# Four tiles of a product-key layer: half of the heads as masked dense products on TensorE, half gathered and summed by products with diagonals

**Trace summary.** One profiled execution on the slowest core, in us unless ns is written; L12 is line 12 of the kernel. 1 busy time (PEld: TensorE's weight loads), 2 busy tenths in 40 slices (PEclk: granted clock), 3 DMA queues, 4 the chain that ended last, 5 costly groups with the idle time before them and its releaser, 6 DMA issues.

```text
span 5966.5 us, 76575 instructions
## 1 busy us (share of the span) xinstructions
PE 3775.7 (63%) x25402; PEld 3217.5 (54%) x25402; DVE 3497.7 (59%) x8650; ACT 1703.9 (29%) x4234; POOL 3899.5 (65%) x4102
## 2 busy tenths in 40 slices
PE   7885888588765877577766776587768775111100
PEld 6774677467655666466655665466656665100000
DVE  0005462866657664866667655766677655866562
ACT  3332333133322332133323332233323332000000
POOL 0000576577777777777767777777777777777775
PEclk8886888688876877687877877687868776555555
DMA  3120343233332333333322333333332332111111
GB/s 105 63 89 24 116 126 115 87 86 104 100 103 93 111 111 105 99 109 110 110 85 70 111 106 104 102 108 111 110 99 65 107 108 65 53 53 53 53 53 40
DMA packets 299868, 540.15 MB, mean 91 GB/s; under 512 B 162465, under 2 KB 221745, under 8 KB 292193
## 3 DMA queue, kind: packets, MB, share of 16 engines
q0 software_dynamic: 131072, 268.70, 15.8%
q1 hardware_dynamic: 168416, 266.61, 13.7%
HBM read 481.90 MB, written 53.10 MB: 90 GB/s over the span
## 4 chain that ended last, share of the span: by engine, by line
POOL 32%; PE 24%; DVE 20%; issue 17%; DMA 4%; ACT 3%; SPq 0%; DVEq 0%; POOLq 0%; ACTq 0%
POOL arena L1284 32%; PE bank L499 5%; PE bank L457 4%; DVE arena L1198 4%; PE bank L430 3%; ACT arena L712 2%; PE bank L531 2%; DMA arena<-in_kvtab,arena 2%; DVE arena L1200 2%; PE bank L546 2%; DVE arena L1116 1%; DVE arena L1125 1%; DVE arena L1119 1%; PE bank L483 1%; DVE arena L1122 1%
## 5 line engine op out<-in xcount | busy, mean ns | idle before, releaser
L1284 POOL DMA_INDIRECT arena<-in_kvtab,arena x4096 | 3898.9, 952 | 2028.9 <-issue 1240.9
L712 ACT ACTIVATE arena<-bank 128x512 f32<-128x512 f32 (+12 forms) x3640 | 1386.5, 418 | 3663.3 <-PE bank L661 1158.2
L1198 DVE TENSOR_TENSOR arena<-arena,bank 128x2048 f32<-128x2048 f32 x256 | 584.1, 2282 | 670.8 <-DMA arena<-in_kvtab,arena 657.6
L1200 DVE TENSOR_REDUCE arena<-arena 128x128 f32<-128x2048 f32 x256 | 935.6, 3655 | 39.4 <-DVE arena L1198 3.0
L430 PE MATMUL bank<-arena 128*64 128x48 f32 x9216 | 814.3, 272 | 41.2 <-ACT arena L712 41.2
L430 PEld LDWEIGHTS bank<-arena 128*64 128x64 f32 x9216 | 796.7, 166 | 79.2 <-issue 78.6
L661 PE MATMUL bank<-arena 128*128 128x128 f32 x128 | 33.9, 418 | 1176.1 <-DVE arena L1200 1176.1
L661 PEld LDWEIGHTS bank<-arena 128*128 128x128 f32 x128 | 22.4, 212 | 1189.9 <-issue 1189.8
L499 PE MATMUL bank<-arena 96*128 96x256 f32 x2048 | 547.0, 418 | 57.1 <-DVE arena L1000 43.8
L499 PEld LDWEIGHTS bank<-arena 96*128 96x128 f32 x2048 | 411.5, 209 | 133.2 <-DVE arena L1000 37.5
L546 PE MATMUL bank<-arena 128*128 128x48 f32 x3072 | 429.4, 310 | 0.0
(11 more groups left out here) (149 smaller groups left out, 3986.9 us busy)
## 6 DMA issues: line engine op xcount, KB each, us to landing
arena<-in_fwt SPq DMA_DIRECT2D x32, 4608.0 KB
arena<-in_kvtab,arena POOLq DMA_INDIRECT x4096
modes_mixed<-arena SPq DMA_DIRECT2D x192, 192.0 KB
arena<-modes_mixed SPq DMA_DIRECT2D x96, 384.0 KB
modes_relu<-arena SPq DMA_DIRECT2D x48, 288.0 KB, 2.6
arena<-modes_relu SPq DMA_DIRECT2D x48, 288.0 KB
arena<-in_w1bd SPq DMA_DIRECT2D x32, 128.0 KB
arena<-in_w2bd SPq DMA_DIRECT2D x24, 64.0 KB
```

Of the source, the lines that this page charges most:

```text
L712: return A_(o, i, f, **kw)
L1198: V.tensor_tensor(kv3, kv3, w[:, h, :].unsqueeze(2).to_broadcast([128, TOPK, 128]), ALU.mult).then_inc(s["bch"], 1)
L1200: V.tensor_reduce(KVs.rearrange("p (c h d) -> p c h d", c=2, h=H)[:, :, h, :], kv.rearrange("p (k c d) -> p c d k", k=TOPK, c=2), AX.X, AL ...
L1284: nc.gpsimd.indirect_dma_start(KV[:, (h % 4) * 2048 + j * 128:(h % 4) * 2048 + j * 128 + 128], None, T["kvtab"], bass.IndirectOffsetOnAxis ...
```

**Old kernel.**

| what | value |
|---|---|
| median of 3 runs | 5936.02 us (5923.79 to 5945.43) |
| the profiled execution: its own time, its span | 5968.27 us, 5966.5 us |
| PE busy in the span | 3775.7 us, 63% |
| PEld (weight loads) busy | 3217.5 us, 54% |
| DVE busy | 3497.7 us, 59% |
| ACT busy | 1703.9 us, 29% |
| POOL busy | 3899.5 us, 65% |
| mean granted TensorE clock | 0.739 |

**Task.**

```python
q = (x @ Wq).reshape(b, n, HEADS, DIM) * DIM ** (-0.5)          # 8 heads, 64 wide
kv_scores, indices = _pk(x, Wq_pk, pk_keys)                     # 16 of 64 x 64 pairs for each token and head
ind = indices + offsets[None, None, :, None]
k = jnp.einsum('bnhk,bnhkd->bnhd', kv_scores, keys_table[ind])
v = jnp.einsum('bnhk,bnhkd->bnhd', kv_scores, values_table[ind])
sim = jnp.einsum('bihd,bjhd->bhij', q, k)
attn = jax.nn.softmax(jnp.where(causal, sim, neg), axis=-1)
out = jnp.einsum('bhij,bjhd->bhid', attn, v)
```

**Change tried.** Tiles 28 to 31 leave the common path. For heads 0 to 3 GpSimd still gathers 16 rows each. Their weighted sum is made on TensorE: ScalarE scales the identity matrix by a column of weights (`diagonal`), and 16 products of such diagonals with gathered rows are added in PSUM (`rows`). For heads 4 to 7 nothing is gathered: the tables of these heads, 8 MB, are loaded whole. In 32 steps a tile TensorE forms 512 of a head's 4,096 pair sums by a product with a 0/1 matrix (`pairs`), ScalarE takes their exponentials (`powers_of`), VectorE zeroes those below the token's threshold (`mask`), TensorE transposes the 512 columns (`flip`), ScalarE copies them out, and TensorE multiplies them with 512 rows of the table (`collect`). The threshold lies midway between the 16th and the 17th best sum, so VectorE also finds a 17th (`ranks`). Softmax sums are divided out when a head is kept (`keep_head`). The attention of the tile before, the lists of the tile behind and the masks are woven together in program order (`dense`); `PACE` gives the declared time of other VectorE work between two masks.

In the diff `STEPS` is 32 and `ND` is 4; all new buffers lie over the tower's weights.

```diff
+GH = 4
+WH = H - GH
+J0 = BP - 4
+SEG = NK * NK // 512
+STEPS = WH * SEG
...
+                else:
+                    if c == CH - 1:
+                        held(sp, "h_d", CH)
+                        sp.dma_start(Sel, T["pairs"]).then_inc(s["sel_in"], 16)
+                        for y in range(WH):
+                            if y == WH - 1:
+                                held(sp, "h1ok", CH)
+                            sp.dma_start(Tab[y], T["kvwide"][y]).then_inc(s["tab_in"], 16)
...
+            def pack(f):
+                held(pe, "fr_se", f + 1)
+                for y in range(WH):
+                    for ax in range(2):
+                        o = ax * 512 + (GH + y) * 64
+                        last = mm(FB[0][64 * ax:64 * ax + 64, y * 128:y * 128 + 128], sim[:, o:o + 64], ident, start=True, stop=True)
+                last.then_inc(s["st_p"], 1)
+            def pairs(t):
+                n, y, q = t // STEPS, t % STEPS // SEG, t % SEG
+                if t == 0:
+                    pe.wait_ge(s["sel_in"], 16)
+                if t % STEPS == 0:
+                    held(pe, "st_e", n + 1)
+                if t >= 2:
+                    pe.wait_ge(s["dw"], t - 1)
+                mm(TB[t % 2][:, :], simT[n % 2][:, y * 128:y * 128 + 128], Sel[:, q * 512:q * 512 + 512], start=True, stop=True).then_inc(s["dz"], 1)
+            def flip(t):
+                pe.wait_ge(s["dw"], t + 1)
+                if t >= 1:
+                    pe.wait_ge(s["dv"], t)
+                for k in range(4):
+                    last = tr(RB[0][:, k * 128:k * 128 + 128], EB[t % 3][:, k * 128:k * 128 + 128], ident)
+                last.then_inc(s["dt"], 1)
+            def collect(t):
+                y, q = t % STEPS // SEG, t % SEG
+                head = t // SEG
+                if t == 0:
+                    pe.wait_ge(s["tab_in"], 16 * WH)
+                if q == 0 and head >= 1:
+                    pe.wait_ge(s["od"], head)
+                    pe.wait_ge(s["og"], head)
+                pe.wait_ge(s["dv"], t + 1)
+                for k in range(4):
+                    last = mm(PB[:, 0:128], WT[t % 2][:, k * 128:k * 128 + 128],
+                              Tab[y][:, (4 * q + k) * 128:(4 * q + k) * 128 + 128], start=(q == 0 and k == 0), stop=(q == SEG - 1 and k == 3))
+                last.then_inc(s["dc"], 1)
+            def rows(n, h):
+                head = GH * n + h
+                held(pe, slot[h], 512 * J0 + 256 * (n + 1))
+                for z in range(2):
+                    pe.wait_ge(s["dg"], 2 * head + z + 1)
+                    for j in range(8):
+                        o = h * 2048 + (8 * z + j) * 128
+                        last = mm(PB[:, 128:256], DG[z][:, j * 128:j * 128 + 128], KV[:, o:o + 128],
+                                  start=(z == 0 and j == 0), stop=(z == 1 and j == 7))
+                    last.then_inc(s["hd"], 1)
+            def dense():
+                pe.wait_ge(s["fr_qe"], J0 + 1)
+                pack(J0)
+                pairs(0)
+                pairs(1)
+                for t in range(ND * STEPS):
+                    n, q = t // STEPS, t % STEPS
+                    g = J0 + n
+                    old, nxt = (g - 1, (g - 1) % 2), g + 1
+                    flip(t)
+                    if t + 2 < ND * STEPS:
+                        pairs(t + 2)
+                    if t >= 1:
+                        collect(t - 1)
+                    if t >= 1 and q % SEG == 0:
+                        rows((t - 1) // STEPS, (t - 1) % STEPS // SEG)
+                    if nxt < BP:
+                        if q == 0:
+                            turn(nxt, nxt % 2, 0, 0)
+                        if q == 1:
+                            pe.wait_ge(s["fr_hT"], nxt + 1)
+                            pe.wait_ge(s["res_d"], g)
+                            if n == 0:
+                                pe.wait_ge(s["bch"], BCH * J0)
+                            look()
+                        if q == 2:
+                            pack(nxt)
+                        if q == 6:
+                            pe.wait_ge(s["kt_e"], g)
+                            ask()
+                    if q == 4:
+                        last_keys(*old)
+                    if q == 5:
+                        scores(*old)
+                    for m, stage in ((19, weights_t), (20, values), (21, out_t), (22, out_proj)):
+                        if q == m:
+                            stage(*old)
+                collect(ND * STEPS - 1)
+                rows(ND - 1, GH - 1)
+                for stage in (last_keys, scores, weights_t, values, out_t, out_proj):
+                    stage(BP - 1, 1)
...
+            def powers_of(t):
+                n, y = t // STEPS, t % STEPS // SEG
+                act.wait_ge(s["dz"], t + 1)
+                if t % STEPS == 0:
+                    act.wait_ge(s["thr"], n + 1)
+                if t >= 3:
+                    act.wait_ge(s["dt"], t - 2)
+                o = (n % 2) * WH + y
+                cp(EB[t % 3], TB[t % 2][:, :], ACT.Exp, bias=nb[:, o:o + 1]).then_inc(s["dx"], 1)
+            def flip(t):
+                act.wait_ge(s["dt"], t + 1)
+                if t >= 2:
+                    act.wait_ge(s["dc"], t - 1)
+                cp(WT[t % 2], RB[0][:, :]).then_inc(s["dv"], 1)
+            def diagonal(n, h, j):
+                g, head, z = J0 + n, GH * n + h, j // 8
+                if j % 8 == 0 and head >= 1:
+                    act.wait_ge(s["hd"], 2 * head - 1 + z)
+                if h == 0 and j == 0:
+                    act.wait_ge(s["fexp"], g + 1)
+                o = (g % 2) * 128 + h * TOPK + j
+                last = cp(DG[z][:, (j % 8) * 128:(j % 8) * 128 + 128], ident, scale=wt[:, o:o + 1])
+                if j % 8 == 7:
+                    last.then_inc(s["dg"], 1)
...
+            def dense():
+                weigh(J0, J0 % 2)
+                pack(J0)
+                powers_of(0)
+                powers_of(1)
+                for t in range(ND * STEPS):
+                    n, q = t // STEPS, t % STEPS
+                    g = J0 + n
+                    old, nxt = (g - 1, (g - 1) % 2), g + 1
+                    flip(t)
+                    if t + 2 < ND * STEPS:
+                        powers_of(t + 2)
+                    for j in range(2):
+                        diagonal(n, q // SEG, 2 * (q % SEG) + j)
+                    if q % SEG == 0 and t > 0:
+                        keep_head((t - 1) // STEPS, GH + (t - 1) % STEPS // SEG)
+                        keep_head((t - 1) // STEPS, (t - 1) % STEPS // SEG)
+                    if nxt < BP:
+                        if q == 0:
+                            take(nxt, nxt % 2, nxt - (BP - TC), CH)
+                            turn(nxt, nxt % 2, 0, 0)
+                        if q == 1:
+                            look(nxt)
+                        if q == 2:
+                            pack(nxt)
+                        if q == 6:
+                            ask(nxt, nxt % 2)
+                        if q == 25:
+                            weigh(nxt, nxt % 2)
+                    for m, stage in ((4, keys), (14, powers), (19, weights_t), (20, values), (21, out_t), (29, root)):
+                        if q == m:
+                            stage(*old)
...
+            woven, due, cap, links = [0], [0.0], [0], [0]
+            def mask(t):
+                n, y = t // STEPS, t % STEPS // SEG
+                o = (n % 2) * WH + y
+                held(dve, "dx", t + 1)
+                V.scalar_tensor_tensor(EB[t % 3], TB[t % 2][:, :], th[:, o:o + 1], EB[t % 3], ALU.is_ge, ALU.mult).then_inc(s["dw"], 1)
+                woven[0] += 1
+            def upto(t):
+                while woven[0] < min(t, ND * STEPS):
+                    mask(woven[0])
+            def weave(us):
+                due[0] += us
+                if due[0] >= PACE:
+                    due[0] -= PACE
+                    if woven[0] < cap[0]:
+                        mask(woven[0])
+            def chain(ins, us):
+                ins.then_inc(s["tch"], 1)
+                links[0] += 1
+                weave(us)
+                held(dve, "tch", links[0])
...
+            def wide_ranks(f):
+                held(dve, "fr_se", f + 1)
+                ranks(simv, Av, Iv, LISTED, DENSE, S17v, f - J0 + 1)
+            def wide_lists(f):
+                wide_candidates(f)
+                wide_rows(f)
+            def wide_candidates(f):
+                k = f % 2
+                V.tensor_copy(Ifv[:, 0:GH], Iv[:, 0:GH])
+                chain(V.tensor_scalar(Ifv[:, H:H + GH], Iv[:, H:H + GH], float(NK), None, ALU.mult), 0.4)
...
+                ranks(candv, Vv, posv, [*range(GH)], [*range(GH, H)], C17v)
+                V.tensor_copy(pos_r, posu[:, 0:GH * TOPK])
+                chain(V.tensor_copy(best, Vv[:, :, 0]), 0.5)
+                low, nx = t17[:, 0:WH], t17[:, WH:2 * WH]
```

(224 more changed lines are left out.)

27 lines of the change are left out of this document (18 added, 9 removed).

**Effect.** Change in run time: -3.7%.

The kernel after took 5737.51 us (median of 4 runs, 5698.03 to 5744.71) against 5940.73 us before (median of 4 runs). The ratio of the runs is 0.9631 with a 95% interval of 0.9595 to 0.9667, faster by 3.7%; the two medians are 203 us apart, which is 3.4% and inside that interval. The span of the profiled execution was 5737.6 us, 229 us under the span before, which belonged to an execution slower than its median.

The account below looks back on a forecast made before the run. Gathers bound the last four tiles, then TensorE would: 5298 + 4 x 120 + 35 = 5813 us against 5966.5, 154 us less. It predicted 5780 us, range 5710 to 5875.

Parts of the forecast that it names:

- The main cause: Last four tiles: gathers set the time, 128 a tile at 1.24 us, 159 us; the change leaves 64, 80 us.
- VectorE's freed time: Changed tiles: VectorE has one 0.69 us mask a step beside some 50 us a tile of own work, staying below TensorE.
- the new limit: Changed tiles: TensorE becomes the limit at 120 us a tile; ScalarE, VectorE and the gathers stay below it.
- The price of a step: Each of 32 dense steps a tile: 16 x 0.24 + 2 x 0.95 = 5.8 us on TensorE at clock 0.50.
- The clock: TensorE in the changed tiles: granted clock 0.91 when kept busy, making 103 us a tile at full clock 113 us.
- The pauses: TensorE in the changed tiles: 7 us a tile of bubbles where VectorE's long operations delay a mask.
- The sum: Whole kernel: 5298 + 4 x 120 + 35 = 5813 us against 5966.5, so 154 us less.
- The start: Dense steps start where tile 27's sums end, near 5298 us.
- the last attention: End of the kernel, after the four changed tiles: 35 us.
- The way to the other side: Changed tiles: waits break up TensorE's steps, clock stays 0.50, 205 us a tile, time near 6120 us; chance of slower 0.09.

**Why the prediction was right, and which terms were mis-sized.**

**The main cause.** The prediction said that the gathers set the time of the last four tiles, and that with half of them gone TensorE would. Right: these tiles were bound by the number of gathers that GpSimd issues, 128 a tile at 1.24 us each, 160 us a tile. With 64 a tile they fit into 80 us, and TensorE's new work, 97 us busy in a tile of 104 to 106 us, takes over as the limit. The four tiles went from 640 to 412 us and the kernel from 5940.73 to 5737.51 us. With every gather of these tiles issued twice and all else as in the changed kernel, it took 5942.43 us, 0.9993 of the time before (0.9975 to 1.0011), and the four tiles took 637.5 us again, with GpSimd idle for 0.3 us at most between gathers and the DMA engines busy for a share of 0.18. Why the count is the lever: by the Trainium skill, GPSIMD Engine Reference, section "Key points", indirect gathers can be issued from GpSimd alone, so another engine could not have taken half of them. No run here tried another engine.

**That VectorE's freed time would not matter.** The prediction put VectorE under TensorE. Right: VectorE was busy for 225 us in four tiles after, 357 before, and with the gathers doubled it had the same 225 us while the gain was gone.

**That TensorE would be the new limit.** Right. The dense stretch runs from the first transposes of the first changed tile to the last products of gathered rows. With half of the table products left out it fell from 412.2 to 379.5 us. It is a near limit: 57 us of records were taken away for 33 us of time. ScalarE and VectorE stayed below it, as forecast, at 71 and 65 us busy a tile against TensorE's 97.

**The price of a step was set too high.** A step handles 512 pair sums of a head, and a record is one TensorE instruction of the trace. The prediction took 0.24 us a record and 0.95 us a 512-column record at a clock of 0.50, so 2.9 us a step at full clock (5.74 us, rounded up, and halved). The step measured 2.64 us, 0.112 us a record in long runs of them. The 1.94 us for eight transposes, from which the price was read, is the length of their row up to the end of the last record. In a stream the next group starts before that end: eight records at the half clock, at 5604.4 us of the profile after, have a row of 1.91 us, and the next group starts 1.71 us behind their start. The price counted the overlapped end once for every group. All of it, with the rounding, is 0.26 x 32 = 8 us a tile.

**The clock was set too low.** The prediction took 0.91 from 50 us early in the kernel (100 to 150 us) with TensorE 100% busy. The two full tiles measured had 0.98, which is 103 / 0.91 - 103 / 0.98 = 8 us a tile. The 0.91 was a mean over two levels and not the rate of a busy engine: in slices of 5 us, all of them 100% busy, six of the ten show 1.00, that from 115 to 120 us 0.76 and the last one 0.50. What brought the clock down there stays open. Together the two terms make the 16 us between the forecast 113 us of work a tile and the measured 97.

**The pauses were right in size.** Forecast 7 us a tile, measured 105.9 - 97.3 = 8.6 and 103.6 - 97.0 = 6.6 us. They were put down to VectorE's long operations alone; the longest, 3.45 us in each of the four tiles, comes from masks that stand behind a wait for ScalarE's square root, of which 1.28 us are a table load. So the size came out although this wait was not foreseen: that is in part luck.

**The sum.** The start was forecast at 5298 us and was 5296.5 (the scores of tile 27, read at 5299.6 us from a row that a window had cut to 9 of its 16 records, began at 5298.8); the dense stretch at 480 us and was 412; the last attention at 35 us and was 29. The sum of 5813 us missed the span of 5737.6 us by 75 us, 68 of them in the dense stretch: a gain of 154 us was forecast from the sum, and the medians gave 203, the two profiled spans 229. The predicted 5780 us came nearer, 42 us off, because it took the 154 us off the median before, 30 us under the profiled execution that the sum was set against. That is no merit of its terms, as the profiled execution after reached its first changed tile as late as that one did. The range of 5710 to 5875 us holds the 5737.51 us.

**The way to the other side did not come.** It had TensorE's steps broken up by waits and the clock at 0.50 all through, for a time near 6120 us. With the masks no longer woven between VectorE's operations, TensorE did pause for up to 13.5 us, and the granted clock of the stretch was still 0.89: behind pauses of 6 us and more four transposes took 1.11 us or more where 0.60 is the full rate, and full rate was back some 4 to 5.5 us later. All of that cost 101 us of stretch, 84 in pauses and 18 in slower records. The kernel, run once, took 5801.6 us; with the 39 us that its part ahead of the change happened to be shorter that is some 5841, still under the lowest run before (5923.79). In these runs TensorE's own work brought the clock back. By the Trainium skill, TensorE: Matmul & The Clock Gate, section "What's actually happening", "the default state is throttled, and activity releases the throttle". The trace agrees: 0.50 with TensorE busy for 65 of 640 us, 0.97 with 385 of 412.

**What to carry to other kernels.**

Where one engine is bound by a count of issues, replacing half of them by work on an idle engine is worth the old limit less the new one, not half of the old: here 160 - 104, not 160 - 80. Price a long dense stream by records in the middle of a long group, start to start, since the rows of short groups overstate it; and read a clock in slices of a few us before it goes into a sum, since a mean over 50 us can hide two levels. Once the new limit is in place, look at what stands between its steps in another engine's program order: one wait for a square root in front of a mask was the longest pause of each tile.

**What was not expected of the hardware.**

- TensorE, which had been idle for 57 us at a mean clock of 0.52, was at full rate after about 10 us of broken work: at 5296.5 us the first four transposes took 1.12 us and the pair product behind them 1.91, and at 5307.1 us the pair product took 1.02.
- Float32 transposes ran at the full rate in this stream, four in 0.44 us, and did not bring the clock down: it was 0.97 with 512 of 2,611 records transposes. A stream of transposes alone was not tried.
- A pause of 3.45 us did not always cost clock. In the kernel after all four were followed by slower records; with the masks not woven, three of the same length, at 5389.3, 5526.0 and 5662.5 us, were followed by transposes at 0.66 us and pair products at 1.02, the full rate. What decides is open.
- The part ahead of the change varies between executions by more than most changes to the end would bring. The sums of tile 27 ended at 5295.8 us in the profile after, at 5292.5 with half of the table products, at 5273.7 with the gathers doubled and at 5256.6 with the masks not woven, though all four have the same program up to there. POOL's waits for head sums before that point were 194.9 us in the first and 153.3 us in the last (waits view), so the 39 us probably lie in how gathers and sums met in the tower's part; that was not shown, and what sets it was not tried. One of the four runs of the kernel after, 5698.03 us, lies some 40 us under the other three.
